# A decoder layer on one core: the q, k, v projection and its trip through DRAM moved one step ahead

**Trace summary.** How to read it: one execution, slowest core, us unless ns; L and a number is a source line. 1 busy time by engine, 2 the same in 40 slices (tenths; PEclk the granted TensorE clock), 3 DMA queues, 4 the chain that set the end, 5 groups by cost and what they waited for, 6 DMA issues and landing times.

```text
span 538.4 us, 11636 instructions
## 1 busy us (share of the span) xinstructions
PE 382.9 (71%) x3714; PEld 304.2 (57%) x3714; DVE 307.3 (57%) x1045; ACT 235.4 (44%) x573; POOL 190.3 (35%) x293
## 2 busy tenths in 40 slices
PE   2266787889897688978978988777661399999000
PEld 2155566768676466766766866555441278777000
DVE  4234433586783637848667577556444167766383
ACT  2012235456455345555545555676211144444144
POOL 5111101223233133242233323365532046666463
PEclk9977898998897979989989799988555599999555
DMA  8333433442443833434335232220001345452553
GB/s 215 98 89 88 119 81 78 118 100 61 111 98 84 297 89 99 101 90 109 71 98 128 51 108 40 51 60 22 20 20 60 100 109 151 145 150 87 185 173 117
DMA packets 97050, 54.81 MB, mean 102 GB/s; under 512 B 71006, under 2 KB 91871, under 8 KB 96736
## 3 DMA queue, kind: packets, MB, share of 16 engines
q1 hardware_dynamic: 93584, 45.61, 32.8%
q0 software_dynamic: 3408, 8.46, 4.3%
HBM read 31.82 MB, written 23.15 MB: 102 GB/s over the span
## 4 chain that ended last, share of the span: by engine, by line
issue 28%; PE 22%; DMA 19%; POOL 17%; DVE 6%; ACT 4%; SPq 3%; POOLq 0%; ACTq 0%
DMA xT_in<-xT_dram 10%; POOL d_rows L906 4%; PE SS L418 3%; PE X L705 3%; DMA d_qkv<-arena 3%; DMA arena<-d_qkv 2%; POOL rstd L915 2%; POOL x2s L887 2%; PE SS L419 2%; PE SS L420 2%; PE SS L681 2%; POOL rstdx L912 2%; POOL x1b L901 2%; POOL rstd L898 1%; POOL qk_g L892 1%
## 5 line engine op out<-in xcount | busy, mean ns | idle before, releaser
L876 POOL CAST xT_hi<-xT_in 128x256 fp32r<-128x256 f32 x16 | 6.4, 398 | 130.5 <-DMA xT_in<-xT_dram 130.5
L973 POOL DMA_INDIRECT d_y<-y_sb,dest x39 | 38.1, 978 | 27.6 <-POOL dest L968 18.4
L730 ACT ACTIVATE arena<-SS 128x512 f32<-128x512 f32 x64 | 34.2, 589 | 28.6 <-PE SS L548 28.6
L560 PE MATMUL X<-ident,qk_g 128*128 128x128 f32 x64 | 15.0, 376 | 42.3 <-POOL qk_g L892 42.3
L1006 DVE TENSOR_REDUCE m_pad<-SS 128x4 f32<-128x512 f32 x64 | 39.7, 682 | 6.0 <-PE SS L449 6.0
L723 ACT ACTIVATE ex<-SS 128x512 f32<-128x512 f32 x64 | 34.6, 598 | 17.5 <-PE SS L602 17.5
L560 PEld LDWEIGHTS X<-ident,qk_g 128*128 128x128 f32 x64 | 9.5, 185 | 48.9 <-POOL qk_g L892 48.9
L906 POOL DMA_INDIRECT d_rows<-x,pos_i x16 | 17.0, 1060 | 55.0 <-DVE pos_i L1092 54.7
L1067 DVE COPY kTs<-X 128x256 f32<-128x256 f32 x16 | 6.8, 425 | 50.3 <-PE X L560 50.3
L418 PE MATMUL X<-wqkv_hi,xT_hi 128*128 128x512 f32 (+1 forms) x64 | 25.4, 397 | 10.5 <-DVE wqkv_lo L1130 9.7
L462 PE MATMUL X<-ex,v2w 128*32 128x128 f32 x512 | 20.1, 289 | 10.9 <-DVE ex L995 10.9
(11 more groups left out here) (225 smaller groups left out, 1156.4 us busy)
## 6 DMA issues: line engine op xcount, KB each, us to landing
d_qkv<-arena SPq DMA_DIRECT2D x16, 512.0 KB, 4.0
arena<-d_qkv SPq DMA_DIRECT2D x16, 512.0 KB, 3.2
xb<-d_rows SPq DMA_DIRECT2D x39, 130.0 KB, 2.1
arena<-d_y SPq DMA_DIRECT2D x16, 256.0 KB, 5.4
xT_in<-xT_dram SPq DMA_DIRECT2D x16, 128.0 KB, 4.1
x_in<-x_dram SPq DMA_DIRECT2D x16, 128.0 KB, 2.5
ctxT_in<-ctxT_dram SPq DMA_DIRECT2D x16, 128.0 KB, 2.1
d_attn<-attn_g SPq DMA_DIRECT2D x16, 128.0 KB, 1.7
```

Source lines behind the costliest of these rows:

```text
L730: nc.scalar.activation(p_s[:, b], SS[b][:], ACT.Exp, scale=SCALE).then_inc(p_exped, 1)
L973: nc.gpsimd.indirect_dma_start(d_y, bass.IndirectOffsetOnAxis(ap=dest[n % NDEST][:], axis=0), y_sb[n % NY][:], None, bounds_check=TRASH - ...
```

**Old kernel.**

| | before |
|---|---|
| time, median of 3 runs (lowest to highest) | 531.77 us (531.25 to 535.81) |
| the profiled execution: its time, its span | 540.13 us, 538.4 us |
| busy in the span: PE, DVE, ACT, POOL | 71%, 57%, 44%, 35% |
| granted TensorE clock, mean | 0.847 of full speed |
| d_qkv store, issue to landing (x16, 512 KB) | 4.0 us |
| load back from d_qkv (x16, 512 KB) | 3.2 us |
| load of xT_in (x16, 128 KB) | 4.1 us |

**Reference program.**

```python
q = (x @ wq.T).reshape(b, s, H, HD)          # k, v alike; H = 16, HD = 16
q = apply_rope(q, inv_freq)                  # k alike
scores = jnp.einsum('bshd,bstd->bsht', q, k) / jnp.sqrt(jnp.float32(HD))
weights = jax.nn.softmax(scores, axis=-1)
attn = jnp.einsum('bsht,bstd->bshd', weights, v)
return attn.reshape(b, s, HIDDEN) @ wo.T
...
x = _layernorm(x + _L0_attn_ref(x, ...))
x = _layernorm(x + _L0_xattn_ref(x, ctx_2048, ...))
x = _layernorm(x + _L0_ffn_ref(x, ...))
```

**Change tried.** The list of tiles of a step gets a new first entry, tN = j + 1. The projection, its evictions, the store, the load back and the split of x go by tN in place of tP; the regrouping, the transposes of qk_g and the evictions of them stay with tP. A step -1 is added, with only tN in it. SyncE loads the next x at the head of a step, ahead of its waits for the projection; GpSimd regroups q and k first in a step, and splits the next x after x2s. The v projection waits for v_out and for qTs_out of the step before. The diff, cut to its core:

```diff
-            return [j - k if 0 <= j - k < B else None for k in range(7)]
+            return [j - k if 0 <= j - k < B else None for k in range(-1, 7)]
...
 # SyncE
-                if tP is not None:
-                    if tP == 0:
+                tN, tP, tQ, tA, tB, tC, tD, tF = tiles(j)
+                if tN is not None:
+                    if tN + 1 < B:
+                        sp.wait_ge(xT_split, 2 * tN + 2)
+                        sp.dma_start(xT_in[:], xT[tN + 1]).then_inc(xT_loaded, 16)
+                    if tN == 0:
                         sp.wait_ge(c_fill, 2)
-                    sp.wait_ge(qk_out, tP + 1)
-                    sp.wait_ge(v_out, tP + 1)
-                    hold(sp, g_loaded, 16 * tP)
+                    sp.wait_ge(qk_out, tN + 1)
+                    sp.wait_ge(v_out, tN + 1)
+                    hold(sp, g_loaded, 16 * tN)
                     sp.dma_start(d_qkv.rearrange("h n w -> n h w"), qkv).then_inc(qkv_stored, 16)
-                    if tP + 1 < B:
-                        sp.wait_ge(xT_split, 2 * tP + 2)
-                        sp.dma_start(xT_in[:], xT[tP + 1]).then_inc(xT_loaded, 16)
-                    sp.wait_ge(qkv_stored, 16 * tP + 16)
-                    hold(sp, avs_done, tP - 2)
-                    sp.dma_start(qkv_g[tP % 3],
+                    sp.wait_ge(qkv_stored, 16 * tN + 16)
+                    hold(sp, avs_done, tN - 2)
+                    sp.dma_start(qkv_g[tN % 3],
...
 # TensorE
-                if tP is not None:
-                    pe.wait_ge(xT_split, 2 * tP + 2)
+                if tN is not None:
+                    pe.wait_ge(xT_split, 2 * tN + 2)
                     hold(pe, v2_out, count(j, 3))
-                    hold(pe, qk_out, tP)
+                    hold(pe, qk_out, tN)
...
-                    hold(pe, qTs_out, tP)
+                    hold(pe, v_out, tN)
+                    hold(pe, qTs_out, j)
...
 # GpSimd
-                if tP is not None and tP + 1 < B:
-                    split_x(tP + 1)
-                if tF is not None:
-                    pool.wait_ge(x2_done, tF + 1)
-                    hold(pool, scattered[tF % 2], 32 * (tF // 2))
-                    nc.gpsimd.tensor_tensor(x2s[tF % 2][:, 0:D + 1], x2[:, tF, 0:D + 1], second[:],
-                                            ALU.add).then_inc(x2s_done, 1)
                 if tP is not None:
                     pool.wait_ge(g_loaded, 16 * tP + 16)
                     hold(pool, tqk_done, tP)
                     nc.gpsimd.tensor_copy(qk_g[:].rearrange("p (m g d) -> p m g d", m=2, g=NG),
                                           qkv_g[tP % 3][:, :, 0:2 * HD].rearrange("p g (m d) -> p m g d", m=2)
                                           ).then_inc(qk_rowed, 1)
+                if tF is not None:
+                    pool.wait_ge(x2_done, tF + 1)
+                    hold(pool, scattered[tF % 2], 32 * (tF // 2))
+                    nc.gpsimd.tensor_tensor(x2s[tF % 2][:, 0:D + 1], x2[:, tF, 0:D + 1], second[:],
+                                            ALU.add).then_inc(x2s_done, 1)
+                if tN is not None and tN + 1 < B:
+                    split_x(tN + 1)
...
 # each engine, ahead of its step(0)
+            step(-1)
             step(0)
```

More of the change, by code:

```diff
@@ L347, in step @@
             def step(j):
-                tP, tQ, tA, tB, tC, tD, tF = tiles(j)
-                if tP is not None:
-                    if tP == 0:
+                tN, tP, tQ, tA, tB, tC, tD, tF = tiles(j)
[4 more added lines that the diff above has]
+                    if tN == 0:
                         sp.wait_ge(c_fill, 2)
-                    sp.wait_ge(qk_out, tP + 1)
-                    sp.wait_ge(v_out, tP + 1)
-                    hold(sp, g_loaded, 16 * tP)
+                    sp.wait_ge(qk_out, tN + 1)
+                    sp.wait_ge(v_out, tN + 1)
+                    hold(sp, g_loaded, 16 * tN)
                     sp.dma_start(d_qkv.rearrange("h n w -> n h w"), qkv).then_inc(qkv_stored, 16)
-                    if tP + 1 < B:
-                        sp.wait_ge(xT_split, 2 * tP + 2)
-                        sp.dma_start(xT_in[:], xT[tP + 1]).then_inc(xT_loaded, 16)
-                    sp.wait_ge(qkv_stored, 16 * tP + 16)
-                    hold(sp, avs_done, tP - 2)
-                    sp.dma_start(qkv_g[tP % 3],
+                    sp.wait_ge(qkv_stored, 16 * tN + 16)
+                    hold(sp, avs_done, tN - 2)
+                    sp.dma_start(qkv_g[tN % 3],
                                  d_qkv.rearrange("h (t g) w -> (h t) g w", g=NG)).then_inc(g_loaded, 16)
@@ L380, in step @@
                     sp.dma_start(wgu_in[:], wgu).then_inc(l_gu, 16)
-            for j in range(STEPS):
+            for j in range(-1, STEPS):
                 step(j)
@@ L474, in step @@
                     pe.wait_ge(p_exped, NB * tA + NB)
-                    if tP is not None:
-                        pe.wait_ge(v_out, tP + 1)
+                    if tN is not None:
+                        pe.wait_ge(v_out, tN + 1)
                     else:
@@ L504, in step @@
                     pe.wait_ge(cuT_out, tD + 1)
-                    if tP is not None:
-                        pe.wait_ge(qk_out, tP + 1)
+                    if tN is not None:
+                        pe.wait_ge(qk_out, tN + 1)
                     else:
@@ L737, in step @@
                                          ).then_inc(x2_done, 1)
-                if tP is not None:
-                    act.wait_ge(qk_done, tP + 1)
-                    hold(act, qkv_stored, 16 * tP)
+                if tN is not None:
+                    act.wait_ge(qk_done, tN + 1)
+                    hold(act, qkv_stored, 16 * tN)
                     copy(qkv[:, :, 0:2 * HD].rearrange("p h (m d) -> p m h d", m=2),
@@ L947, in _ @@
             pool.wait_ge(c_const, 6)
-            for j in range(4):
+            for j in range(-1, 4):
                 if j == 3:
@@ L996, in step @@
                                                 ).then_inc(clipped, 1)
-                if tP is not None:
-                    dve.wait_ge(v_done, tP + 1)
-                    hold(dve, qkv_stored, 16 * tP)
+                if tN is not None:
+                    dve.wait_ge(v_done, tN + 1)
+                    hold(dve, qkv_stored, 16 * tN)
                     nc.vector.tensor_copy(qkv[:, :, 2 * HD:3 * HD], X[3][:, 0:D].rearrange("p (h d) -> p h d", d=HD)
```

**Effect.** Change in run time: -7.1%.

| | before | after |
|---|---|---|
| time, median (lowest to highest) | 533.79 us (531.25 to 541.59, 4 runs) | 495.51 us (495.13 to 497.74, 4 runs) |
| ratio to before, 95% interval | | 0.929 (0.923 to 0.935) |
| the profiled execution: its time, its span | 540.13 us, 538.4 us | 495.66 us, 493.9 us |
| busy in the span: PE, DVE, ACT, POOL | 71%, 57%, 44%, 35% | 74%, 62%, 47%, 39% |
| PE busy | 382.9 us | 367.2 us |

The before column takes in one more run of it beside the kernel after. The bytes are the same (54.81 MB).

What follows compares the result with a forecast made beforehand. TensorE, working in fixed order, was taken to carry the time, with its long gap ahead of the transposes of qk_g. Sum: 531.8 - 34 - 10 - 4 + 5, about 489 us, range 478 to 507.

Steps and rivals of the forecast that it cites:

- Waits removed: TensorE's wait ahead of the transposes of qk_g: gone in every step but the first, about 34 of 42.3 us.
- the first trip's price: First step: the first store (4.04 us) and a load after it still stand, about 8 of the 42.3 us.
- The gain of the filling steps: In the filling steps the next projection runs beside the trip through DRAM: some 4 us saved.
- Clock: TensorE products behind the gap run faster: 1 to 1.5 us in each of about eight steps, 10 us saved.
- New waits: Shorter steps uncover waits: attention scores on kT, router's transposes on x2, VectorE's queue; 0.3 us a step, 5 us added.
- The way to the other side: Late x: GpSimd's split delays rstd1, the gap moves to the cross scores; 536 us; slower was given 0.03.

**Why the prediction was right, and which terms were off.**

**The main cause.** The kernel went from 533.8 to 495.5 us (ratio 0.929, 0.923 to 0.935) because the store and load of a tile's q, k and v, about 7.2 us in sequence, no longer stand between its projection and its transposes in the same step, and because GpSimd's new order and the early load of x keep the split of the next x from taking their place. The wait of TensorE ahead of those transposes fell from 42.3 us in 16 steps to 1.4 us in one. That the trip is off the path was shown by making it longer: with each store issued twice, some 4 us more in each of 16 steps, the kernel took 504.4 us, and a steady step stayed at 17.95 us. The Trainium skill has the general rule, on the page "DMA: Bandwidth & Descriptors", section "Rules for kernel authors": issue a transfer early, compute, and wait on its semaphore late; this trace agrees, with 1.4 us of the 42.3 left.

**The three parts work together, which the prediction did not price.** It put the whole gain on the trip and named GpSimd's split of the next x and a late landing of x only as a risk. With the trip ahead but both of these undone, the kernel took 518.4 us, 15 us faster than before and not 38; with these two alone, the trip left in its step, 537.5 us, 1.0% slower than before. With the trip ahead, the early load without the new order gave 502.5 us, and the new order without the early load 508.2 us. Once the trip is a step ahead, the next thing that holds up the regrouping is the one that stands ahead of it on GpSimd, the split of the next x, and behind a late x the next projection waits as well.

**Waits removed: right in mechanism and size.** The prediction took 34 of the 42.3 us, leaving about 8 us in the first step as the first trip's price. The trace shows 33.6 us less of this wait in the other 15 steps. In the first step the wait itself fell from 8.7 to 1.4 us, but the transposes came only 1.0 us earlier (21.6 against 22.59 us): the time was filled with the next tile's projection and a 3.1 us wait for that tile's x. The gain of the filling steps, where the next projection runs beside the trip, was set at 4 us beside their waits; the transposes of the fourth tile came 6.2 us earlier, of which the waits of the three steps between them account for 4.9. That leaves 1.3 us, after a wait for attn in one of these steps that grew by 2.0 us; the clock differs in them too, so this term is not known more closely.

**Clock: the size holds for TensorE's busy time, and its worth in time stays open.** The prediction saw that matrix products behind the gap were slower, and put the clock at 10 us. It took the time of one product from two views: 1.91 us in a timeline, and 0.86 us as a piece of a chain; the timeline of that quick step has 1.03 us, so the product lost 0.9 us and not 1.05. In nine steps, from tile 5 to tile 14, with the same work in both kernels, TensorE's busy time fell from 163.3 to 150.2 us, by 13.1 us, in a profiled execution of before that was itself 6 us over its median. In the ten steps from tile 5 to tile 15 the granted clock was 0.82 to 0.92 eight times, a mix of the levels 1.2 and 2.4 GHz, behind gaps of 1.1 to 6.9 us; twice, behind gaps of 1.3 and 1.8 us, it stayed at 1.00. It is 1.00 in all ten now. With products of constants in the gap of the old kernel the same steps had 0.93 to 1.00. The Trainium skill, "TensorE: Matmul & The Clock Gate", Part 1, says "the default state is throttled, and activity releases the throttle"; these windows agree. But with those products the time fell by only 0.5% (531.7 us), since the transposes still had to await the trip. That run does not split the 38 us cleanly, as its products outlast the shorter gaps, so what the clock alone is worth of the 38 us stays open. In one step it shows in the time: with GpSimd's old order put back in the kernel after, the step from tile 0 to tile 1 took 15.3 us at a granted clock of 0.61, against 11.9 us at 0.99 for the same work.

**New waits: the term that failed.** The prediction allowed 5 us, 0.3 us a step, for waits that shorter steps uncover. The wait of the cross scores on ScalarE, whose last exponentials of the self-attention stand behind the layer norm's x1, grew from 0.9 to 9.1 us: 3.05 us in the step behind the expert weights, else mostly 0.5 us a step. The wait for attn grew by 2.0 us, in a filling step. Together that is 10.2 us and not 5; the first step's wait for x, 3.1 us, lies within the 8 us that were left there. The 5 us too few would make up most of the 6.5 us by which the time lies above the forecast of 489 us. TensorE's busy time fell by more than the clock term, and that the errors partly cancel is luck.

**The way to the other side** was that a late x would hold up GpSimd's rstd1, and the gap move to the cross scores. In one step it came about just so: x was issued behind the expert weights, its split ended at 165.3 us, rstd1 started then, and the cross scores waited 3.05 us. In the steady steps it did not, as x is now issued before the projection's store: the split is done at 195.2 us in a step whose rstd1 starts at 201.2. Nor would a late x alone have brought the 536 us that the prediction set for it. With only its load put back behind the store, and GpSimd's new order kept, the kernel took 508.2 us; in two of its steady steps GpSimd had done the split and stood still for 1.4 and 1.8 us before it could start rstd1. The cross scores waited 12.7 us there in all.

**What to carry to other kernels.**

A trip through DRAM that a step both starts and waits for is worth a pipeline stage of its own; whether it is then off the path is tested by making it longer. When a long wait goes, look at what stands ahead of the freed instruction in its engine's fixed order, and at what feeds that: here the order and an earlier load were worth 23 of 38 us, and less than nothing by themselves. Allow more than a token for the waits that come to light: here a dependency that had cost 0.9 us in all became 0.5 us in nearly every step.

**What the runs showed of the hardware.**

GpSimd and VectorE slow each other here. GpSimd's copy to qk_g took 0.61 us in the kernel before; in the steady steps of the kernel after it runs beside VectorE's clipping of the exponentials, and takes 0.90 us:

```profile
191.41 2.02 DVE L998 TENSOR_SCALAR ex<-ex,ex_top 128x512 f32<-128x512 f32 x4
...
192.24 0.90 POOL L888 COPY qk_g<-arena 128x512 f32<-128x512 f32 x1
```

In the kernel after with GpSimd's old order put back, where the two do not meet, they took 1.66 and 0.61 us:

```profile
216.86 1.66 DVE L998 TENSOR_SCALAR ex<-ex,ex_top 128x512 f32<-128x512 f32 x4
220.96 0.61 POOL L895 COPY qk_g<-arena 128x512 f32<-128x512 f32 x1
```

The Trainium skill, "GPSIMD Engine Reference", section "Key points", says that GpSimd shares its SBUF interfaces with VectorE and contends with some of its instructions; the trace agrees, with 0.90 against 0.61 us and 2.02 against 1.66 us. It cost no time here: the steady steps are 17.95 us in both kernels.

The kernel also became steadier: its runs lie within 2.6 us, where those of before lie within 10.3 us, and its steady steps within 0.02 us of each other. The clock, which moved between its two levels in most steps before, suggests itself as the reason, but that was not tested. Against it as the only reason speaks that the kernel after with both smaller parts undone, in which the granted clock still fell to 0.86 behind the expert weights, had four runs within 1.2 us.
